# Attention scores on the two row halves of TensorE, maxima taken singly between score parts

**Trace summary.** One profiled execution on the slowest core, in us unless ns is written; L12 is line 12 of the kernel. 1 busy time (PEld: TensorE's weight loads), 2 busy tenths in 40 slices (PEclk: granted clock), 3 DMA queues, 4 the chain that ended last, 5 costly groups with the idle time before them and its releaser, 6 DMA issues. The chain is left out here.

```text
span 4118.3 us, 55134 instructions
## 1 busy us (share of the span) xinstructions
PE 3429.1 (83%) x18602; PEld 2193.9 (53%) x18602; DVE 2332.4 (57%) x5829; ACT 1489.0 (36%) x2154; POOL 714.7 (17%) x693
## 2 busy tenths in 40 slices
PE   5678999899999589998499577769968999957994
PEld 5432333378888444555466344458855233326883
DVE  6667888632224446775511277745256888855334
ACT  0134666522223034554121122213413566633441
POOL 0100000011123200000066200013340000016637
PEclk9887999989999788999599799979988899977997
DMA  3144722032147152221534200023526122125776
GB/s 113 47 123 166 251 78 62 12 123 95 63 165 247 50 165 75 73 72 27 171 68 89 64 11 15 6 85 118 169 90 188 52 57 63 49 73 166 236 207 200
DMA packets 250869, 430.65 MB, mean 105 GB/s; under 512 B 48502, under 2 KB 170550, under 8 KB 248406
## 3 DMA queue, kind: packets, MB, share of 16 engines
q1 hardware_dynamic: 162742, 287.79, 22.8%
q0 software_dynamic: 38912, 92.32, 8.0%
q10 hardware_dynamic: 48960, 47.20, 3.4%
HBM read 269.74 MB, written 186.78 MB: 111 GB/s over the span
## 5 line engine op out<-in xcount | busy, mean ns | idle before, releaser
L1045 DVE TENSOR_REDUCE a_nm<-a_pR 128x1 f32<-128x512 f32 (+3 forms) x1536 | 877.6, 618 | 151.9 <-PE a_pR L911 81.4
L1008 ACT ACTIVATE a_P<-a_pST 128x1024 f32<-128x1024 f32 (+3 forms) x768 | 663.2, 914 | 405.4 <-PE a_pST L934 255.1
L911 PE MATMUL a_pR<-a_ks,a_qs 96*128 96x512 bf16 (+3 forms) x1536 | 551.8, 372 | 35.4 <-DVE a_pO L1036 28.5
L934 PE MATMUL a_pST<-a_qs,a_ks 99*128 99x512 bf16 (+3 forms) x1536 | 435.9, 357 | 7.0 <-DMA a_qs<-a_dm 5.7
L911 PEld LDWEIGHTS a_pR<-a_ks,a_qs 96*128 96x128 bf16 x1536 | 145.0, 98 | 451.0 <-DVE a_nm L1045 304.2
L948 PE MATMUL a_pO<-a_P,a_V 128*17 128x512 f32 (+3 forms) x3072 | 365.7, 548 | 1.4 <-ACT a_P L1008 1.3
L934 PEld LDWEIGHTS a_pST<-a_qs,a_ks 99*128 99x128 bf16 x1536 | 149.8, 99 | 138.0 <-ACT a_P L1008 12.7
L2594 PE MATMUL m0s_pY<-m0s_W,m0s_hT 128*128 x768 | 179.8, 389 | 0.2 <-issue 0.2
L2053 PE MATMUL m3s_pH<-m3s_W,m3s_xTs 128*128 x704 | 172.3, 388 | 1.7 <-issue 1.7
L1622 POOL DMA_INDIRECT m1e_rows<-m_dxn,m_token x64 | 61.8, 966 | 638.4 <-POOLq L1468 619.2
L1714 DVE TENSOR_SCALAR m1e_y<-m1e_pY,m_gain 128x256 f32<-128x256 f32 x64 | 31.0, 484 | 226.1 <-PE m1e_pY L1676 226.1
(11 more groups left out here) (538 smaller groups left out, 6368.9 us busy)
## 6 DMA issues: line engine op xcount, KB each, us to landing
a_qs<-a_dq SPq DMA_DIRECT2D x576, 64.0 KB, 2.3
m0s_rows<-expert_rows SPq DMA_DIRECT2D x48, 512.0 KB, 4.0
m3s_rows<-expert_rows SPq DMA_DIRECT2D x88, 256.0 KB, 3.5
expert_y<-m3s_ysb ACTq DMA_DIRECT2D x88, 256.0 KB
a_dq<-a_qp SPq DMA_DIRECT2D x72, 256.0 KB, 4.2
a_dk<-a_kp SPq DMA_DIRECT2D x72, 256.0 KB, 2.4
a_ks<-a_dk SPq DMA_DIRECT2D x96, 192.0 KB, 3.1
a_ks<-a_dk SPq DMA_DIRECT2D x96, 128.0 KB, 3.0
```

The source lines that it names most:

```text
L911: last = nc.tensor.matmul(o[:, 0:keys], a.qs[0:KS, slot, j, t * P:(t + 1) * P], a.ks[0:KS, slot, j, 0:keys], start=True, stop=not causal)
L934: last = nc.tensor.matmul(o[:, lo:S], a.ks[0:KM, slot, 2 * pair + j, kt * P:(kt + 1) * P], a.qs[0:KM, slot, 2 * pair + j, lo:S], start=Tru ...
L1008: nc.scalar.activation(Pb[:, k % 2, 2 * pair:2 * pair + 2, lo:S], pST[:, pair, :, lo:S], ACT.Exp, scale=float(DH) ** -0.5).then_inc(s.exp, 1)
L1045: nc.vector.tensor_reduce(nm[:, step % 2, t, j:j + 1], bank(unit)[:, 0:keys], AX.X, ALU.max, negate=True).then_inc(s.used_dve, 1)
```

**Timings so far.**

| what | value |
|---|---|
| median of 3 runs | 4118.06 us (4112.65 to 4118.67) |
| profiled execution, its own time | 4119.98 us |
| profiled execution, span | 4118.3 us |
| TensorE matmul busy | 3429.1 us (83%) |
| VectorE busy | 2332.4 us (57%) |
| ScalarE busy | 1489.0 us (36%) |
| GpSimd busy | 714.7 us (17%) |
| reductions to maxima, all three stages | 1536, 877.6 us busy |
| maxima matmuls / score matmuls / value matmuls, busy | 551.8 / 435.9 / 365.7 us |

**Reference program.**

```python
scores = einsum('bhqd,bhkd->bhqk', q, k) / sqrt(16)
if causal:
    scores = where(tril(ones(512, 512)), scores, -inf)
probs = softmax(scores, -1)
out = einsum('bhqk,bhkd->bhqd', probs, v)
out = out.transpose(0, 2, 1, 3).reshape(B, 512, 256) @ Wo
```

**Change tried.** The six products lie in two tiles for each operand: four of them (64 rows) in `ql` and `kl`, two and the maxima rows (35 rows) in `qr` and `kr`. Each tile holds two heads, one on rows 0 to 63 and one on rows 64 to 127. A score is now two matmuls, of the four products and of the two; a maximum is one matmul of the four products alone. Within a half step (two heads of a key tile) matmuls alternate between the row halves, with one maximum ahead of the score parts and one behind. The extras and the value matmuls of the preceding key tile stand between the two half steps. The causal masks become two matmuls of 64 rows and 64 columns each. GpSimd, not VectorE, splits the maxima. A group is loaded by 18 transfers instead of 9.

```diff
-PAIRS = ((0, 0), (0, 1), (0, 2), (1, 0), (1, 1), (2, 0))
-KS = DH * len(PAIRS)
-KM = KS + 3
+HALF = P // 2
+KR = 2 * DH
+KM = KR + 3
...
-        a.qs, a.ks = sb(tag + "_qs", [P, RING, 4, S], BF16), sb(tag + "_ks", [P, RING, 4, S], BF16)
+        a.ql, a.kl, a.qr, a.kr = (sb(f"{tag}_{n}", [P, RING, 2, S], BF16) for n in ("ql", "kl", "qr", "kr"))
...
 def load_group(sp, a, n):
...
+    slot, own, two = n % RING, slice(2 * hg, 2 * hg + 2), 2 * DH
+    for c in range(2):
+        at = c * HALF
+        q, k = (a.d[name][b].rearrange("r (d l) c t -> c (r d) l t", d=DH)[c][:, own] for name in "qk")
+        for tile, row, part in ((a.ql, 0, q[0:two]), (a.ql, two, q[0:two]),
+                                (a.kl, 0, k[0:two]), (a.kl, two, k[DH:two]), (a.kl, two + DH, k[0:DH]),
+                                (a.qr, 0, q[two:two + DH]), (a.qr, DH, q[0:DH]),
+                                (a.kr, 0, k[0:DH]), (a.kr, DH, k[two:two + DH])):
+            sp.dma_start(tile[at + row:at + row + part.shape[0], slot], part).then_inc(a.s_slot[slot], 16)
+
+
+GROUP_LOADS = 16 * 18
...
-                        for early in range(HG * (n - 1), min(HG * n, RING)):
-                            load_group(sp, a, early)
+                    if 0 < n <= RING:
+                        load_group(sp, a, n - 1)
...
-        if kt == 0 and 0 <= step - 1 < NG:
+        if kt == 1 and 0 <= step - 1 < NG:
             out.append(("turn", step - 1, 0))
...
+    def max_unit(i):
+
+        return 2 * (i // (2 * NT)) + i % 2, i % (2 * NT) // 2
...
-                    sp.dma_start(a.qs[KS:KM, n % RING], d_max[u].rearrange("(r h) t -> r h t", h=4)).then_inc(mr[u], 16)
+                    for c in range(2):
+                        rows = a.qr[c * HALF + KR:c * HALF + KM, n % RING]
+                        sp.dma_start(rows, d_max[u].rearrange("(r l c) t -> c r l t", l=2, c=2)[c]).then_inc(mr[u], 16)
...
+            @block.gpsimd
+            def _(pool):
+                go = Steps(pool, s.pool)
+                for n in range(NG):
+
+                    wait_used(pool, ("max", n, NU - 1))
+                    if n >= 2:
+                        wait_used(pool, ("turn", n - 2, 0))
+                    m = mm[:, n % 2]
+                    go(nc.gpsimd.tensor_copy(m[:, :, 0], nm[:, n % 2]))
+                    go(nc.gpsimd.tensor_tensor(nr[:], nm[:, n % 2], m[:, :, 0], ALU.subtract))
+                    go(nc.gpsimd.tensor_copy(m[:, :, 1], nr[:]))
+                    nc.gpsimd.tensor_tensor(m[:, :, 2], nr[:], m[:, :, 1], ALU.subtract).then_inc(s.mm, 1)
+                    pool.wait_ge(s.mm, n + 1)
...
+                def masked(o, at, j, mask):
+
+                    for h in range(2):
+                        last = nc.tensor.matmul(o[:, at + h * HALF:at + (h + 1) * HALF], mask[own_rows(j), h],
+                                                g.identb[own_rows(j), own_rows(j)], start=False, stop=h == 1)
+                    return last
+
+                def maximum(step, i):
...
-                    last = nc.tensor.matmul(o[:, 0:keys], a.qs[0:KS, slot, j, t * P:(t + 1) * P],
-                                            a.ks[0:KS, slot, j, 0:keys], start=True, stop=not causal)
+                    last = nc.tensor.matmul(o[:, 0:keys], a.ql[own_rows(j), slot, j // 2, t * P:(t + 1) * P],
+                                            a.kl[own_rows(j), slot, j // 2, 0:keys], start=True, stop=not causal)
...
+                def half_step(step, n, kt, pair):
+
+                    i = NT * kt + 2 * pair
+                    scoring, leading = 0 <= n < NG, step < NG
+                    if leading:
+                        maximum(step, i)
+                    if scoring:
+                        if kt == 0 and pair == 0:
+                            pe.wait_ge(mr[n % 2], 32 * (n // 2) + 32)
+                        wait(pe, s.exp, 2 * (n * NT + kt) + pair - 1)
+                        four_pairs(n, kt, pair, 1)
+                    if leading:
+                        mask_maximum(step, i)
+                    if scoring:
+                        four_pairs(n, kt, pair, 0)
+                        two_pairs(n, kt, pair, 1)
+                        last = two_pairs(n, kt, pair, 0)
                         if causal:
+                            masked(pST[:, pair, 1], kt * P, 1, a.half_q)
+                        else:
+                            last.then_inc(s.ST, 1)
+                    if leading:
+                        maximum(step, i + 1)
+                    if scoring and causal:
+                        masked(pST[:, pair, 0], kt * P, 0, a.half_q).then_inc(s.ST, 1)
+                    if leading:
+                        mask_maximum(step, i + 1)
...
                         k = n * NT + kt
-                        if 0 <= n < NG:
-                            scores(n, kt, 0)
-                        maxima(step, NT * kt)
-                        if 0 <= n < NG:
-                            scores(n, kt, 1)
-                        maxima(step, NT * kt + 1)
-                        if 0 <= k - 1 < NG * NT:
-                            values(k - 1)
-                        maxima(step, NT * kt + 2)
+                        half_step(step, n, kt, 0)
                         for what, i, j in extras(step, kt):
...
                                 project_output(i, j)
-                        maxima(step, NT * kt + 3)
+                        if 0 <= k - 1 < NG * NT:
+                            values(k - 1)
+                        half_step(step, n, kt, 1)
...
-                def split_maxima(n):
```

More of the change, by code:

```diff
@@ L446, in head_attention @@
             a.mask_q, a.mask_k = sb(tag + "_mask_q", [P, P], BF16), sb(tag + "_mask_k", [P, P], BF16)
+            a.half_q, a.half_k = sb(tag + "_half_q", [P, 2, P], BF16), sb(tag + "_half_k", [P, 2, P], BF16)
         if kind == "self":
@@ L475, in projecting_heads @@
     names = ("load", "const", "scaled", "dve", "xn", "xT", "xTc", "cT", "cTc", "q", "qsw", "k", "ksw", "v", "vc", "qm", "qr",
-             "km", "kr", "qf", "kf", "qa", "qb", "qc", "qd", "ka", "kb", "kc", "kd", "wq0", "wq1", "wk0", "wk1", "kv0", "kv1")
+             "km", "kr", "qf", "kf", "qa", "qb", "qc", "qd", "ka", "kb", "kc", "kd", "wq0", "wq1", "wk0", "wk1", "kv0", "kv1", "half")
     Sems = namedtuple("Sems", names)
@@ L543, in _ @@
                         sp.wait_ge(s.wk0 if n == 1 else s.wk1, NW)
-                        for early in range(HG * (n - 1), min(HG * n, RING)):
-                            load_group(sp, a, early)
+                    if 0 < n <= RING:
+                        load_group(sp, a, n - 1)
+                if causal:
+                    sp.wait_ge(s.const, 7)
+                    for half, mask in ((a.half_q, a.mask_q), (a.half_k, a.mask_k)):
+                        for c in range(2):
+                            for h in range(2):
+                                sp.dma_start(half[c * HALF:(c + 1) * HALF, h], mask[h * HALF:(h + 1) * HALF]).then_inc(s.half, 16)
+                    sp.wait_ge(s.half, 16 * 8)
                 for name in "qk":
@@ L553, in _ @@
                 pool.wait_ge(s.const, 1)
-                nc.gpsimd.memset(a.ks[KS:P], 1.0).then_inc(s.const, 1)
+                nc.gpsimd.memset(a.kr[KR:HALF], 1.0).then_inc(s.const, 1)
                 pool.wait_ge(s.const, 2)
+                nc.gpsimd.memset(a.kr[HALF + KR:P], 1.0).then_inc(s.const, 1)
+                pool.wait_ge(s.const, 3)
                 if causal:
                     nc.gpsimd.memset(a.mask_q[:], 0.0).then_inc(s.const, 1)
-                    pool.wait_ge(s.const, 3)
+                    pool.wait_ge(s.const, 4)
                     nc.gpsimd.memset(a.mask_k[:], 0.0).then_inc(s.const, 1)
-                    pool.wait_ge(s.const, 4)
+                    pool.wait_ge(s.const, 5)
                     nc.gpsimd.affine_select(out=a.mask_q[:], in_=a.mask_q[:], compare_op=ALU.is_ge, fill=MASKED, base=0,
@@ L705, in _ @@
                 all_x = g.x
-                dve.wait_ge(s.const, 2)
+                dve.wait_ge(s.const, 3)
                 def norm(n):
@@ L807, in attending @@
     self_attn, causal, biased = kind == "self", kind == "causal", kind == "biased"
-    names = ("zero", "S", "used_dve", "used_act", "dve", "mm", "mw0", "mw1", "mr0", "mr1", "ST", "exp", "pv", "oev", "stats")
+    names = ("zero", "S", "used_dve", "used_act", "dve", "pool", "mm", "mw0", "mw1", "mr0", "mr1", "ST", "exp", "pv", "oev", "stats")
     Sems = namedtuple("Sems", names)
@@ L824, in extras @@
         if 0 <= b < B and k < 3:
-            out += {(0, 1): [("back", b, 0)], (0, 2): [("back", b, 1)], (0, 3): [("back", b, 2)], (1, 1): [("back", b, 3)],
-                    (1, 2): [("front", b, 0)], (1, 3): [("front", b, 1)], (2, 1): [("out", b, 0)],
-                    (2, 2): [("out", b, 1)]}.get((k, kt), [])
-        return out
+            out += {(0, 2): [("back", b, 0)], (0, 3): [("back", b, 1)], (1, 0): [("back", b, 2)], (1, 2): [("back", b, 3)],
```

(82 more changed lines are left out.)

**Predicted.** TensorE's own stream was taken to set the pace, with VectorE next. Gains of 45 us in the biased stage, as much in the self stage and 5 in the causal sum to 95 us: 4023 us, from 3945 to 4085.

**Effect.** New time over old: 1.0248, so slower.

The changed kernel takes 4218.55 us (median of 4 runs, 4216.15 to 4221.61) against 4117.97 us: ratio 1.0248, 95% interval 1.023 to 1.0265. It is some 100 us slower; the forecast was 95 us faster. Most of the change lies in and around the three attention stages.

| us | self | causal | biased | all else | span |
|---|---|---|---|---|---|
| before | 423.6 | 349.8 | 413.4 | 2931.5 | 4118.3 |
| after | 460.9 | 376.0 | 416.6 | 2962.7 | 4216.2 |

The account below looks back on a forecast made before the run.

Parts of the forecast that it names:

- two row halves stream together: Attention key tiles: twelve half-height matmuls take six slots, 1.32 us; 0.44 us saved a key tile, 56 us a stage.
- The rival forecast: Key tiles: halves do not stream together, twelve matmuls cost about 225 us more, kernel 4343 us; slower given 0.12.
- the next limit: Biased stage: VectorE is next after TensorE, 11.6 us a step less four splits, 10.9 us.
- allowed 12.1 us: Biased stage step: 12.1 us left after bank waits and one more array layout change for each key tile.
- the 45 us expected in the biased stage: Biased stage: 1.4 us saved in each of 32 steps, 45 us.
- 18 issues and the maxima's way: SyncE: 18 loads, 10 us at most, with the maxima's way over DRAM nearly fill a 12 us step, limiting the gain.
- forecast: 5 less: Causal stage: 5 us gained, as matmuls are shorter and masks double in number.
- some 379 were forecast: Self stage: as much gained as in the biased stage, 45 us.

**Why the prediction was wrong.**

The forecast was 95 us faster (4023 us); the kernel became 101 us slower. The main causes are two new waits for which the forecast's sum had no term: the value matmuls' new place, which makes a serial loop through ScalarE, and the 18 loads ahead of the maxima in SyncE's queue. Moving the value matmuls behind the second half step took 64 us off (4154.3 us); loading nine transfers a step instead of 18, with the upper row half left out and so half the bytes, took 47 us off (4171.9 us); halving the issues with all bytes kept, together with the values moved, took 98 us off (4120.9 us), back to the kernel before within 0.3%. That is half of the 196 us between forecast and result.

- **Right: two row halves stream together.** It was forecast that twelve half-height matmuls cost six slots of 0.22 us. In the trace after, two matmuls start in each slot, at 3458.00, 3458.23 and 3458.45 us. The Trainium skill, "TensorE: Matmul & The Clock Gate", Part 3, says that matmuls on different row groups overlap; the trace agrees. The rival forecast, that the halves would run one after another and cost 225 us, is refuted; that the kernel did get slower, as it said, has other causes.
- **Wrong: what comes next when TensorE has less to do.** The forecast took VectorE as the next limit, with 10.9 us of work a step, and allowed 12.1 us; the order of the value matmuls had no part in it. Instead a loop over two engines came first. Before, the values of the preceding key tile stood behind both pairs of scores of a key tile; now they stand between the two half steps. TensorE runs its matmuls in the order of the program, so the scores of the second half step stand behind the value matmuls, which wait for the exponential of the second half step before: 0.99 + 0.86 + 1.02 us and hand-overs make 2.92 us a key tile. The Trainium skill, "TensorE: Matmul & The Clock Gate", Step-by-step: what each phase is for, says that matmuls stay in program order; the trace shows them so. With the extras, a round of four steps took 55.4 us, against 54.3 before: the 45 us expected in the biased stage became a loss of 3. With the values moved alone the round took 49.7 us, 12.4 a step, near the 12.1 that the forecast had allowed; the stage then took 380.9 us instead of 416.6 (413.4 before the change). So for this stage the sum was nearly right, for a kernel in which the values stand elsewhere. Even there VectorE was not the limit: its work was as forecast, 295.3 us busy of 340, or 10.8 a step, but TensorE was busy 336.3 of the 340.
- **Wrong: the loads were put into the sum at nothing.** The forecast saw that 18 issues and the maxima's way fill nearly a step of 12 us and called it a limit, but put no term for it into the sum. SyncE works in order: load the maxima rows, issue the fill (a copy of 2 to 2.5 MB, in the first steps of the self stage), issue 18 loads, then write the next maxima and wait until they land. Where fills are under way that landing took 8.2 us, and the round 19.3 us, against a step of 13.9 in the biased stage, which has no fills. The landing is not new: SyncE waited 166.9 us for landings in the whole kernel before and 164.0 after. What is new is the time of the issues, 8.9 us for 18 loads and 1.5 for the rows where 4.5 and 0.2 stood before; SyncE's idle time until the next maxima are turned fell from 654.2 us, in 94 of the 96 steps, to 244.9, in 59, and with nine loads a step it was back at 564.7, in 94. TensorE stood waiting for the rows, and its granted clock over that part fell from 0.99 to 0.86 of full, that is, part of the time at 1.2 instead of 2.4 GHz, after these pauses. The first 12 steps of the self stage took 199.6 us instead of 165.9: 34 of the 37 us that this stage lost (460.9 us instead of 423.6 from its first to its last split of the maxima). With nine loads a step the waits for the rows fell from 56.6 to 14.5 us, the self stage from 460.9 to 436.0, the causal from 376.0 to 353.8 (349.8 before the change); the biased one, where the loop was the slower of the two, did not move (418.1).
- **Issues rather than bytes.** SyncE's queue moved 287.8 MB before and 288.0 after. With the values moved, loading two groups by 18 transfers of twice the size left bytes (287.9 MB) and packets (222,422 instead of 233,654) nearly as they were, and yet took the self stage from 441.9 to 429.1 us and the causal from 378.0 to 354.1.
- **The two hide each other.** With the values moved alone the causal stage gained nothing (378.0 us instead of 376.0): it ran into SyncE sooner, and its granted clock fell from 0.99 to 0.90. With the values moved and the maxima on GpSimd's queue it took 343.2 us, 7 less than the 349.8 before the change (forecast: 5 less), and the biased stage 376.0, 37 less (forecast: 45). In the self stage the same kernel took 508.5 us, since on that queue the maxima's write stood behind a fill issued earlier.
- **Not in the sum at all: 31 us outside the stages, as measured from first to last split.** The stages lost 37, 26 and 3 us; the rest of the span grew from 2931.5 to 2962.7 us. Counted to the first and from the last matmuls of the parts around the stages, some 16 us of it are the tails of the three stages, 4 to 8 us each, and some 20 us the projections ahead of the causal and of the biased stage; other parts got shorter. The trace shows one place where it arises: the projections store the last query parts over the same SyncE queue, 9 us after VectorE made them (3275.1 against 3266.1 us) instead of at once, since a group's 18 loads stand ahead. No run tested this part.
- **Open.** With the values moved and the loads paired the kernel is still 98 us above the forecast. About half of that is the self stage, 429.1 us where some 379 were forecast: its first 12 steps still took 190.1 us, against 165.9 before. Another 23 us lie outside the stages. No run took these away.

**What to carry to other kernels.**

When the busiest engine is made cheaper, follow the in-order queues round every loop that remains (here TensorE, ScalarE, TensorE, and SyncE's write, landing, load) and add its terms; here the longest loop, not the next busiest engine, became the new step. Put the consumers of a slow engine's result as far behind its producer in an in-order queue as the buffers allow. More and smaller transfers are to be priced as time ahead of the one transfer that somebody waits for.

**What the runs showed of the hardware.**

A transfer took SyncE 0.45 to 0.55 us to issue whether it moved 64 KB or 32 KB: 18 took 8.9 us (476.18 to 485.03). Of 128 and 64 KB, in the run with paired loads, nine took 4.6 us (503.15 to 507.78), so the size made no difference. The nine of 64 to 192 KB before took 4.0 to 6.7 us. A few bytes can cost more than many: the two 6 KB loads of the maxima rows took 1.5 us to issue, the one 12 KB load before 0.24. A 12 KB write by SyncE landed in 1.35 us in the calm biased stage (issued at 3455.33, next step of its queue at 3456.68) and in 8.2 us while a 2.5 MB fill and a group's loads were under way (485.13 to 493.32); on GpSimd's queue the same write took 8.7 us beside a fill (473.38 to 482.08), so another queue did not get it past the fill. Two matmuls on 64 rows each, of 512 columns, started in each slot of 0.22 us, with the weights changed at every one.
